# Gated cross-attention and routed experts on one core: both expert sums in internal DRAM, rows numbered by partition first, output written by plain DMAs

### What is the reference?

```python
x = x + tanh(g_xattn[0]) * xattn(layernorm(x), ctx, ctx)      # sigmoid attention, per batch of 64 tokens
n = layernorm(x)
scores = sigmoid(n @ gate_w.T)
topk_idx, topk_w = route_tokens(scores, bias_corr)            # 4 experts of 32, within 4 groups of 8
pos   = cumsum(one_hot(e_flat)) - 1 at e_flat                 # place of a token in its expert
valid = pos < 128
ye    = relu2(xe @ up_w.T) @ down_w.T                         # xe: the 128 gathered rows of an expert
routed = sum over the 4 experts of where(valid, ye[e, pos], 0) * topk_w
shared = relu2(n @ shared_up.T) @ shared_down.T
out = x + tanh(g_ffn[0]) * (routed + shared)
```

### Which lines change?

Both expert sums are now internal DRAM tensors (`sum_0`, `sum_1`), zeroed in the first stage; `x1` is no longer stored and stays in `rows_all`, and the shared part is kept in the slots of the transposed rows (`kept_t`). The rows of `tok_rows` and of the sums are numbered by partition first (row = 32 x place in tile + tile), so that a group is one contiguous run per partition; the numbers handed to the indirect DMAs are computed accordingly. At the end VectorE adds both sums and the shared part to `x1`, the shared part of the early groups already within the expert stage, and SyncE writes `out` with plain DMAs, the last group in two halves. The norm multiplies by `rstd` and adds a `shift`, instead of subtracting the mean and multiplying by `rstd`, so GpSimd computes `neg` and `shift` for all columns.

```diff
-    second_sum = nc.dram_tensor("second_sum", (TOKENS + P, D), fp32, kind="Internal").ap()
+    sums = [nc.dram_tensor(f"sum_{i}", (TOKENS + P, D), fp32, kind="Internal").ap() for i in range(2)]
-        second_in = [c4[0], c4[1], q4[0], q4[1]]
+        sum_in = [[t[:, :, :].rearrange("p j d -> p (j d)") for t in (c4[0], c4[1])] +
+                  [t[:, :, :, :].rearrange("p j c d -> p (j c d)") for t in (ct4[0], ct4[1])],
+                  [t[:, :, :].rearrange("p j d -> p (j d)") for t in (q4[0], q4[1])] +
+                  [sig_all[:, i].rearrange("p b c d -> p (b c d)") for i in range(2)]]
-        tok_groups = tok_rows[0:TOKENS].rearrange("(g j p) d -> g p j d", j=J, p=P)
+        tok_groups = tok_rows[0:TOKENS].rearrange("(p g j) d -> g p (j d)", g=GROUPS, j=J)
-        second_groups = second_sum[0:TOKENS].rearrange("(g j p) d -> g p j d", j=J, p=P)
+        sum_groups = [t[0:TOKENS].rearrange("(p g j) d -> g p (j d)", g=GROUPS, j=J) for t in sums]
...
-                    store_x1(s - 1, 1 - h)
-                    zero_second(s - 1)
+                    zero_sums(s - 1)                 # both sums
...
+            sp.wait_ge(scattered[0], scattered_by(E - 2))
+            load_sum(0, 0)
+            load_sum(0, 1)
             sp.wait_ge(scattered[1], scattered_by(E - 1))
-            for n in range(GROUPS):
-                if n >= 4:
-                    sp.wait_ge(second_merged, n - 3)
-                sp.dma_start(second_in[n % 4][:, :, :], second_groups[n]).then_inc(second_loaded[n % 4], 16)
+            load_sum(1, 0)
+            load_sum(1, 1)
+            for n in (2, 3):
+                load_sum(0, n)
+                load_sum(1, n)
+            for n in range(GROUPS - 1):
+                sp.wait_ge(halves_done, 2 * n + 2)
+                sp.dma_start(out_groups[n], rows_all[:, n * J:n * J + J, :]).then_inc(out_stored, 16)
+                if n + 4 < GROUPS:
+                    load_sum(0, n + 4)
+                    load_sum(1, n + 4)
+            for half in range(2):
+                sp.wait_ge(halves_done, 2 * GROUPS - 1 + half)
+                t = TILES - J + 2 * half
+                sp.dma_start(out_groups[GROUPS - 1][:, 2 * half:2 * half + 2, :], rows_all[:, t:t + 2, :]).then_inc(out_stored, 16)
+            sp.wait_ge(out_stored, 16 * (GROUPS + 1))
...
             def norm(c, cols):
                 pool.tensor_scalar(ve[:, cols], mv[c % 2][:, cols, 1], EPS, None, op0=ALU.add).then_inc(norm_self, 1)
-                if with_first: ... neg, shift for the columns of the first norm alone
+                wait(pool, rstd_ready, norms[0])
+                pool.tensor_scalar(neg[:, cols], mv[c % 2][:, cols, 0], -1.0, None, op0=ALU.mult).then_inc(norm_self, 1)
...
+                pool.tensor_tensor(shift[c % 2][:, cols], neg[:, cols], rstd[c % 2][:, cols], ALU.mult).then_inc(rstd_ready, 1)
             def norm_apply(b):
-                    last = pool.tensor_scalar(rows[b % ROWS_RING][:, j, 0:D], rows_all[:, b * J + j, :], mv[b % 2][:, j, 0:1],
-                                              rstd[b % 2][:, j:j + 1], op0=ALU.subtract, op1=ALU.mult)
+                    last = pool.tensor_scalar(rows[b % ROWS_RING][:, j, 0:D], rows_all[:, b * J + j, :], rstd[b % 2][:, j:j + 1],
+                                              shift[b % 2][:, j:j + 1], op0=ALU.mult, op1=ALU.add)
...
-                pool.indirect_dma_start((out, second_sum)[sum_of(e)], bass.IndirectOffsetOnAxis(ap=tok_id[:, e:e + 1], axis=0),
+                pool.indirect_dma_start(sums[sum_of(e)], bass.IndirectOffsetOnAxis(ap=tok_id[:, e:e + 1], axis=0),
                                         y_e[e % RING][:, :], None, compute_op=ALU.add).then_inc(scattered[sum_of(e)], 16)
...
-            pool.wait_ge(scattered[0], scattered_by(E - 2))
-            for n in range(GROUPS):
-                pool.wait_ge(second_merged, n + 1)
-                pool.dma_start(out_groups[n], rows_all[:, n * J:n * J + J, :], accum_op=ALU.add).then_inc(shared_added, 16)
...
-                nc.scalar.activation(rows_all[:, t, :], bank[2 + j % 2][:, 0:D],
+                nc.scalar.activation(kept_t(n, slice(j, j + 1)), bank[2 + j % 2][:, 0:D],
                                      ACT.Copy, scale=tg[:, 1:2]).then_inc(y_kept, 1)
...
-                do(V.scalar_tensor_tensor(tok_part[:, half], tile_sums[:, half], float(P), in_tile[:, half], op0=ALU.mult, op1=ALU.add))
+                do(V.scalar_tensor_tensor(tok_part[:, half], in_tile[:, half], float(TILES), tile_sums[:, half], op0=ALU.mult, op1=ALU.add))
...
+            def add_shared(n, tiles, semaphore):
+                dve.wait_ge(y_kept, J * n + tiles.stop)
+                own.wait()
+                x1_rows = rows_all[:, n * J + tiles.start:n * J + tiles.stop, :].rearrange("p (c h) d -> p c h d", h=2)
+                V.tensor_tensor(x1_rows, x1_rows, kept_t(n, tiles), ALU.add).then_inc(semaphore, 1)
...
+                for n in range(GROUPS):
+                    if expert_of((n, 2 * HC - 1)) == e - 1 and e < E:
+                        add_shared(n, slice(0, J), dve_self)
...
             for n in range(GROUPS):
-                dve.wait_ge(y_kept, J * n + J)
-                dve.wait_ge(second_loaded[n % 4], 16 * (n // 4 + 1))
-                V.tensor_tensor(rows_all[:, n * J:n * J + J, :], rows_all[:, n * J:n * J + J, :], second_in[n % 4][:, :, :],
-                                ALU.add).then_inc(second_merged, 1)
+                for i in range(2):
+                    dve.wait_ge(sum_loaded[i][n % 4], 16 * (n // 4 + 1))
+                do(V.tensor_tensor(sum_in[0][n % 4], sum_in[0][n % 4], sum_in[1][n % 4], ALU.add))
+                x1_rows = rows_all[:, n * J:n * J + J, :].rearrange("p j d -> p (j d)")
+                last = V.tensor_tensor(x1_rows, x1_rows, sum_in[0][n % 4], ALU.add)
+                if expert_of((n, 2 * HC - 1)) < E - 1:
+                    last.then_inc(halves_done, 2)
+                else:
+                    own.mark(last)
+                    for half in range(2):
+                        add_shared(n, slice(2 * half, 2 * half + 2), halves_done)
```

More of the change, by code:

```diff
@@ L60, in gated_xattn_moe_block @@
         slot_half = sb("slot_half", [P, 1])
+        slot_spare = sb("slot_spare", [P, 1])
         ones = sb("ones", [P, P], bf16)
@@ L178, in gated_xattn_moe_block @@
         routed = sem("routed")
-        x1_stored = [sem(f"x1_stored_{i}") for i in range(2)]
         rows_stored = [sem(f"rows_stored_{i}") for i in range(ROWS_RING)]
@@ L213, in gated_xattn_moe_block @@
         scattered = [sem(f"scattered_{i}") for i in range(2)]
[L214 to L217, removed]
+        sums_zeroed = sem("sums_zeroed")
+        sum_loaded = [[sem(f"sum_loaded_{i}_{k}") for k in range(4)] for i in range(2)]
+        halves_done = sem("halves_done")
+        out_stored = sem("out_stored")
         block = ctx.enter_context(nc.Block())
-        tok_groups = tok_rows[0:TOKENS].rearrange("(g j p) d -> g p j d", j=J, p=P)
+        tok_groups = tok_rows[0:TOKENS].rearrange("(p g j) d -> g p (j d)", g=GROUPS, j=J)
         out_groups = out[0:TOKENS].rearrange("(g j p) d -> g p j d", j=J, p=P)
-        second_groups = second_sum[0:TOKENS].rearrange("(g j p) d -> g p j d", j=J, p=P)
+        sum_groups = [t[0:TOKENS].rearrange("(p g j) d -> g p (j d)", g=GROUPS, j=J) for t in sums]
         def xt_bank(b, dc):
@@ L236, in rows_t, with kept_t @@
             return xt_all[:, :, n * TG:n * TG + TG]
+        def kept_t(n, tiles):
+            return rows_t(n).rearrange("p c (h d) -> p c h d", d=D)[:, tiles.start // 2:(tiles.stop + 1) // 2,
+                                                                    tiles.start % 2:(tiles.start % 2 + 1 if tiles.stop - tiles.start == 1 else 2), :]
         def split_t(part, n):
@@ L301, in _, with zero_sums @@
             sp.dma_start(out[TOKENS:TOKENS + P], zeros[:, 0:D]).then_inc(dump_rows_zeroed, 16)
-            sp.dma_start(second_sum[TOKENS:TOKENS + P], zeros[:, 0:D]).then_inc(dump_rows_zeroed, 16)
+            for i in range(2):
+                sp.dma_start(sums[i][TOKENS:TOKENS + P], zeros[:, 0:D]).then_inc(dump_rows_zeroed, 16)
             sp.dma_start(su_raw, shared_up.rearrange("p (c h) -> p c h", h=TG)).then_inc(shared_loaded, 16)
             sp.dma_start(sdT[:, :, :].rearrange("p c e -> p (c e)"), shared_down).then_inc(shared_loaded, 16)
[L306 to L311, removed]
+            def zero_sums(b):
+                for i in range(2):
+                    sp.dma_start(sum_groups[i][b].rearrange("p (j d) -> p j d", d=D),
+                                 zeros[:, 0:D].unsqueeze(1).to_broadcast([P, J, D])).then_inc(sums_zeroed, 16)
             def store_rows(b):
                 sp.wait_ge(routed, b + 1)
-                sp.dma_start(tok_groups[b], rows[b % ROWS_RING][:, :, :]).then_inc(rows_stored[b % ROWS_RING], 16)
```

(63 more changed lines are left out.)

### What does the profiler show before the change?

The page is one execution under the profiler, slowest core; times in us unless marked ns, Lnnn a source line. Parts: engine busy times, 40 slices in busy tenths (PEclk is TensorE's granted clock), DMA queues, the critical chain, the costliest instruction groups (busy, mean ns, idle before and its releaser), DMA issues.

```text
span 304.6 us, 4671 instructions
## 1 busy us (share of the span) xinstructions
PE 245.6 (81%) x1513; PEld 185.9 (61%) x1513; DVE 165.6 (54%) x680; ACT 130.1 (43%) x231; POOL 163.7 (54%) x169
## 2 busy tenths in 40 slices
PE   0795697979778898979978888898897899999830
PEld 0452464646445564777757777686786698888620
DVE  3264258798984876857756344544543545263110
ACT  2876154556564634444863233133223315463410
POOL 4418644546291826610156877778877786346110
PEclk9998597999997999979999999999999999999985
DMA  6978161939574632160624777868786875499994
GB/s 197 393 306 289 49 199 46 322 110 311 194 229 148 208 128 89 64 232 9 208 79 112 153 180 162 161 157 181 153 185 163 167 171 90 55 356 238 220 198 73
DMA packets 36919, 53.19 MB, mean 175 GB/s; under 512 B 3104, under 2 KB 28320, under 8 KB 36896
## 3 DMA queue, kind: packets, MB, share of 16 engines
q1 hardware_dynamic: 26528, 39.79, 40.1%
q0 software_dynamic: 10368, 13.11, 25.9%
HBM read 30.98 MB, written 21.91 MB: 174 GB/s over the span
## 4 chain that ended last, share of the span: by engine, by line
PE 51%; POOL 16%; issue 14%; DMA 9%; ACT 4%; DVE 3%; SPq 1%; POOLq 0%; DVEq 0%
PE psum L639 11%; PE psum L651 11%; PE psum L755 9%; PE psum L746 9%; POOL xe L443 6%; PE psum L671 5%; DMA second_sum<-y_e,tok_id 4%; PE psum L662 4%; POOL out L450 4%; POOL second_sum L450 3%; DMA xe<-tok_rows,tok_id 3%; ACT sig_all L620 2%; POOL rows L402 2%; DMA gin<-gates 1%; DVE stats L873 1%
## 5 line engine op out<-in xcount | busy, mean ns | idle before, releaser
L755 PE MATMUL psum<-sdT,hT 128*128 128x256 f32 x256 | 59.2, 381 | 1.3 <-ACT hT L542 1.3
L746 PE MATMUL psum<-xs,su 128*128 128x512 f32 x192 | 52.1, 414 | 1.3 <-ACT relu_h L537 1.3
L755 PEld LDWEIGHTS psum<-sdT,hT 128*128 128x128 f32 x256 | 47.2, 190 | 7.5 <-ACT hT L542 1.8
L443 POOL DMA_INDIRECT xe<-tok_rows,tok_id x32 | 33.7, 1053 | 30.0 <-DVE tok_id L1019 20.5
L639 PE MATMUL psum<-c,q 64*128 64x256 f32 x256 | 39.5, 433 | 9.6 <-ACT q L486 9.6
L556 ACT ACTIVATE rows_all<-psum,tg 128x256 f32<-128x256 f32 x32 | 15.2, 475 | 60.4 <-PE psum L755 60.4
L746 PEld LDWEIGHTS psum<-xs,su 128*128 128x128 f32 x192 | 35.4, 193 | 8.8 <-ACT relu_h L537 1.7
L402 POOL TENSOR_SCALAR rows<-rows_all,mv,rstd 128x256 f32<-128x256 f32 x32 | 39.3, 1239 | 0.9
L1041 DVE TENSOR_SCALAR y_e<-psum,xe 128x256 f32<-128x256 f32 x32 | 15.5, 484 | 43.9 <-PE psum L790 42.5
L494 ACT ACTIVATE sig_all<-psum 128x1024 f32<-128x1024 f32 x32 | 32.7, 1022 | 14.6 <-PE psum L639 13.6
L651 PE MATMUL psum<-sig_all,ct 128*64 128x256 f32 x256 | 37.9, 420 | 0.0
(11 more groups left out here) (100 smaller groups left out, 360.1 us busy)
## 6 DMA issues: line engine op xcount, KB each, us to landing
ct<-expert_w SPq DMA_DIRECT2D x32, 256.0 KB, 3.2
tok_rows<-rows SPq DMA_DIRECT2D x8, 576.0 KB, 3.8
ct<-ctx_cols SPq DMA_DIRECT2D x8, 512.0 KB, 5.4
out<-rows_all SPq DMA_DIRECT2D x8, 512.0 KB, 4.7
second_sum<-zeros SPq DMA_DIRECT2D x8, 512.0 KB, 5.8
out<-rows_all POOLq DMA_DIRECT2D x8, 512.0 KB, 13.7
rows_all<-x SPq DMA_DIRECT2D x7, 512.0 KB, 6.6
c<-ctx_rows SPq DMA_DIRECT2D x7, 512.0 KB, 5.4
```

What stands on the lines that cost most here:

```text
L443: pool.indirect_dma_start(xe[e % RING][:, :], None, tok_rows, bass.IndirectOffsetOnAxis(ap=tok_id[:, e:e + 1], axis=0)).then_inc(gathered[ ...
L746: last = nc.tensor.matmul(bank[c % 2][:, :], su2[a][:, dc, c * P:c * P + P], rows_part, start=(i == 0), stop=(i == 3 * DC - 1))
L755: last = nc.tensor.matmul(bank[2 + j % 2][:, 0:D], hT[:, c, j * P:j * P + P], sdT[:, c, :], start=(c == 0), stop=(c == HC - 1))
```

### What were the times without the change?

| | before |
|---|---|
| time, median of 3 runs (lowest to highest) | 306.47 us (304.76 to 309.34) |
| profiled execution: its own time / its span | 306.32 us / 304.6 us |
| TensorE matmul busy (share of span) | 245.6 us (81%) |
| TensorE weight load busy | 185.9 us (61%) |
| VectorE busy | 165.6 us (54%) |
| GpSimd busy | 163.7 us (54%) |
| ScalarE busy | 130.1 us (43%) |
| DMA moved | 53.19 MB, mean 175 GB/s |

### What was predicted before the run?

TensorE was taken to set the end until 292.0 us, then a 12.6 us tail. Plain stores save 3 to 4 us, late loads and GpSimd's extra operations take some back; summed as about 3 us less: 303.5 us, range 297 to 310.

### Did it help?

The edit saved 6.5% of the run time.

The changed kernel takes 287.07 us (median of four runs, 283.50 to 289.57) beside 307.90 us for the kernel before (four runs, 304.76 to 310.57): a ratio of 0.935, 95% interval 0.918 to 0.953. The profiled execution took 286.68 us, its span is 284.9 us. That is some 20 us less, where about 3 us less were forecast.

A forecast was written before the change was run, and what follows sets the result against it.

The forecast's parts named there:

- the new `neg` and `shift`: GpSimd's extra operations, on the path only in the last groups of the first stage: 0.5 to 0.8 us lost once.
- off the path in the first stage: First stage: GpSimd's extra operations were said to lie on the path only in its last groups, costing 0.5 to 0.8 us.
- The tail: Kernel's end, after TensorE's last shared piece at 292.0 us: 12.6 us before, the part the change was said to act on.
- the plain stores at the end: Kernel's end: a plain 256 KB store lands in about 3 us, accumulating transfers in 13.7; 3 to 4 us less.
- ScalarE and VectorE done 1.1 us behind TensorE: Kernel's end: the last ScalarE piece takes 0.5 us, then VectorE adds only half a group, about 0.6 us.
- the loads might be late: Kernel's end: 12.6 MB in about 30 us may leave DMA engines behind, taking back 1 to 2 us.
- the 4.6 us at the end without traffic: Kernel's end: some 4.6 us in which nothing moves, behind the last bytes, were expected to stay.
- The rival named in the prediction: Expert loop: rows 32 apart make gathers and scatters land later, 0.3 us more per expert, 313 us; slower by over 2%: 0.16.

### Why was the prediction wrong?

**The main cause.** The time fell from 307.90 to 287.07 us because GpSimd normalizes a tile of 128 x 256 in 573 ns instead of 1239 ns, and TensorE waited for exactly that operation in every one of the eight groups of the first stage. With the multiply-and-add norm alone put into the old kernel, which took 306.06 us in the same series, the time was 288.53 us (ratio 0.947, interval 0.940 to 0.954); with the whole change but the old subtract-and-multiply norm it was 305.04 us (ratio 1.003, interval 0.995 to 1.010). The slow part is the subtraction as the first of the two steps: with the scalars taken from tiles of the same layout, adding the negated mean took 564 ns per tile and 286.28 us in all, subtracting the mean 1234 ns and 302.66 us.

**The norm was priced as a small loss.** This is the step that failed. The prediction charged the new `neg` and `shift` with 0.5 to 0.8 us and had no term for the normalization itself, which gives it the same price in both forms. The price of these two is right in size: 0.2 us each per group. But the main operation became shorter by 0.67 us per tile, 2.7 us per group, 21.3 us over eight groups (39.1 to 17.8 us busy, between the kernel with the subtraction put back and the changed one). The prediction gave no reason for leaving it out; both forms are one instruction with two arithmetic steps on the same tile, and look alike. The trace of the old kernel held a warning: a subtraction of two tiles of 1024 elements took GpSimd 2354 ns, 2.3 ns per element, while the normalization of 256 elements took 1239 ns, 4.8 ns per element. One instruction at twice the cost per element of its neighbour on the same engine was a reason to ask which form it might have otherwise. That it was the subtraction could not be read there.

**GpSimd was put off the path in the first stage.** The prediction let it count only in the last groups. TensorE idled 20.3 us ahead of the transpositions of the normed rows, spread over all eight groups. The profile books 14.1 us of it as "issue" and only 6.2 us under GpSimd, and the chain's share by engine follows that label; in the groups so labelled the transposition begins 0.1 us after GpSimd's last tile (78.30 behind 78.20 us). With the subtraction put back the idle time is 22.3 us and the first gather of the expert stage goes out at 149.20 us; with the multiply-and-add it is 7.8 us, and the gather goes out at 133.52 us. So 14.5 of these 15.7 us are waits that are gone; TensorE's granted clock from 25 to 60 us was 0.90 with the subtraction and 0.95 without it, which can account for part of the rest. Not all of the 21.3 us of shorter normalization come out, since the shorter operation meets TensorE still busy in some groups: it waited in eight of them before and in four after.

**The tail came out near its forecast size by two misses that cancel.** A gain of 3 to 4 us less some losses was forecast for the plain stores at the end. Behind TensorE's end the span ran on for 12.6 us before, 8.0 us after, so the tail gave 4.6 us. But the forecast had ScalarE and VectorE done 1.1 us behind TensorE. VectorE worked until 5.3 us behind it (282.2 beside 276.9 us), since its additions for the last three groups could not start before a load of a sum landed at 270.5 us; that the loads might be late was foreseen, at 1 to 2 us. In return, of the 4.6 us at the end without traffic, which the forecast kept, about 1 us was left: the DMA share was 1.02 from 283 to 284 us and 0.07 from there to the end at 284.9. The forecast's total does not follow from its terms either: 3 to 4 us, less 1 to 2 us for late loads and 0.5 to 0.8 us for the norm, leave 0.2 to 2.5 us and not 3.

**The tail's gain did not show in the time.** From the first scatter to TensorE's end the changed kernel needed 133.2 us instead of 130.3. The whole difference lies between the first and the last scatter (101.9 beside 99.0 us); from the last scatter to TensorE's end both need 31.3 us. One scatter kept GpSimd busy for 1647 to 1659 ns in the mean in the five kernels with two internal sums, and for 1589 to 1604 ns in the two with the old storage: 1.8 us over 32 scatters (52.8 beside 51.0 us). Why, and whether this is what lengthens the stage, is not settled: the stretch itself took 131.2 to 134.3 us in the four other kernels with two internal sums, and 131.3 us in the old kernel with the new norm alone, with one trace of each. It was not the row numbers, since with the old ones it took 134.3 us and the gathers landed in the same 3.6 us. The whole change without the new norm came out at a ratio of 1.003, with an interval that allows a gain of half a per cent but not the forecast 3 us. Beside the old kernel with the new norm alone the whole change was a little faster, 287.07 against 288.53 us, with runs that overlap. So everything but the norm is worth little, and how much stays open.

**The rival named in the prediction**, later gathers and scatters because neighbouring tokens lie 32 rows apart, did not occur: their landings were 3.6 and 4.2 us with the new numbers, 3.6 and 4.3 us with the old ones, in otherwise the same kernel (287.07 and 288.72 us), and 3.6 and 4.0 us in the kernel before.

### What carries over to other kernels?

Compare the time per element of an engine's instructions with each other, also where the engine seems to be off the path; one that stands out by a factor of two may have a cheaper form of the same arithmetic, as here (x - mean) * rstd written as x * rstd + shift. Idle time called "issue" in the chain is not idle for nothing: look up which engine wrote the operand, and whether its last write ends just before the wait does. And take the waits of each engine as a sum over the stage before putting another engine off the path: 20 us ahead of one line of TensorE held most of the answer here.

### What was new of the hardware?

On GpSimd, a two-step operation of a float32 tile with scalars per partition took 564 to 573 ns for 256 elements when its steps were an addition and a multiplication, in either order, and 1232 to 1239 ns when the first was a subtraction. A plain subtraction of two tiles was not slow: 2354 ns for 1024 elements. The page "GPSIMD Engine Reference" of the Trainium skill (section "Elementwise — side-by-side cycle accounting") puts an addition of two tensors at some 2.6 cycles per element, and a tight loop at 1.8 at best; its section "Specifications" gives the clock as 1.2 GHz. By these figures 1024 elements of two tensors are 2.2 us and 256 elements 0.38 to 0.55 us, estimates without the cost of starting an instruction. The trace's 2354 ns lie just above the first, and the 564 to 573 ns just above the second, though that operation reads one tensor and two scalars per partition; the 1239 ns lie at more than twice it.

The accumulating DMAs at the old kernel's end were slow as a stream: with a DMA share of 1.23 they moved 205 GB/s just before TensorE's end, against 407 GB/s at a share of 1.04 for the plain loads and stores of the new one (windows of 5 us, first before, then after). Smaller pieces are not the cause, since the changed kernel with the old row numbers, which loads its sums in pieces of 1 KB, still moved 366 GB/s with plain ones. But the accumulating ones were issued by GpSimd and the plain ones by SyncE, and no run separates the accumulation from the queue:

```profile
285.00:290.00 5.00, 5.00 (x24) 4.42 (x24) 0.00 (x0) 0.95 (x2) 0.20 (x1) 1.00 1.23 205
```

```profile
270.00:275.00 5.00, 5.00 (x24) 4.40 (x24) 4.27 (x5) 0.95 (x2) 0.00 (x0) 1.00 1.04 407
```
